# Half 0 projected by 32-column tiles and attention by 32-row tiles, with half 0's later chain placed earlier

### Which function is being tuned?

```python
x = _unfold_patches(inputs)                              # 64 patches of 256
g = _noisy_linear(x, W1_w, W1_b, W1_sw, W1_sb, eps_in1, eps_out1)
x = g * jnp.tanh(jax.nn.softplus(g)) * _noisy_linear(x, W2_w, W2_b, ...)
h = concat([cls_tok, x @ W3_w.T + W3_b + pos])           # 8 x 65 x 128
n = _layernorm(h)
Q = (n @ Wq.T + bq).reshape(B * 8, 65, 16)               # head g: rows 65g..65g+64 of the
K = (n @ Wk.T + bk).reshape(B * 8, 65, 16)               # 520 chunks of 16 channels
V = (n @ Wv.T + bv).reshape(B * 8, 65, 16)
attn = softmax(einsum('bqd,bkd->bqk', Q, K) * 16 ** -0.5)
ctx = einsum('bqk,bkd->bqd', attn, V).reshape(B, 65, 128)
h = h + layernorm(ctx @ Wo.T + bo + n) * gamma + beta
flat = _layernorm(_layernorm(h)) * ln_scale + ln_bias
# router on flat, then shared SwiGLU + top 2 of 4 experts of the chosen group
return h + out_shared + routed
```

### What does the change do?

Half 0's q, k and v are projected by matmuls of 32 output channels (16 of them zero) for each chunk and image, 96 in all, which write image i at partition 32i at once; VectorE adds the bias of q and k as it reorders them, and ScalarE reorders v, whose bias is added behind its transposes. Half 1 keeps the projection by three matmuls and the DMAs; GpSimd alone reorders it. A unit of the attention is four heads of two images. Its scores are eight matmuls over 32 partitions each; its context comes out already transposed, from 16 matmuls of 32 columns, eight of which sum the probabilities. The reciprocal is a logarithm and an exponential on ScalarE. The transposes of the context and their copies are gone. Half 0's attention output and norms lie in units 4 to 6. The matmuls on zeros (`keep_warm`) are placed anew, and half 1's patch gate comes straight behind half 0's.

```diff
-UG = 2
-UNIT = UG * HI
-UNITS = GROUPS // UG
+PART = GROUPS // 2
+UI = 2
+UNIT = UI * PART
+UNITS = GROUPS * HI // UNIT
...
-WARM_START = (1, 2)
-WARM_REGROUP = 1
 WARM_ROUTE = 2
-WARM_TAIL = 2
-WARM_UNIT = 128
+WARM_UNIT = 1
+WARM_CONTEXT = 5
...
+        def tile_bank(c):
+            return (2, 0, 5)[c]
+
+        def tiles(c, half, n=1):
+            b = tile_bank(c) + half
+            return PS[:, b:b + n, 0:HT].rearrange("p b (j t) -> p b j t", t=TOKENS)
+
+        def qkv_bank(c):
+            return (4, 7, 7)[c]
...
+        def score_banks(n):
+            return 2 if n == ALL_UNITS - 1 else UI * ((n + 1) % 2)
 
         def scores(n):
+            b = score_banks(n)
+            return PS[0:TOKENS, b:b + UI, 0:HT].rearrange("p i (g k) -> p i g k", k=TOKENS)
+
+
+        probTs = PS[0:TOKENS, 4:4 + UI, 0:HT].rearrange("p i (g k) -> p i g k", k=TOKENS)
+
+        CTX_BANK = 6
+
+        def context_rows(pair, i=0, n=UI):
+            return slice(64 * pair + 32 * i, 64 * pair + 32 * i + 32 * n)
+
+        def context(pair, i=0, n=UI):
+            return PS[context_rows(pair, i, n), CTX_BANK, 0:HT]
+
+        def denominator(pair, i=0, n=UI):
+            return PS[context_rows(1 - pair, i, n), CTX_BANK, 0:HT]
...
+            sp.wait_ge(s_qkv, 3)
+            sp.wait_ge(s_zero, 1)
+            for i in range(HI):
+                sp.dma_start(qkv_c[32 * i:32 * i + DH].rearrange("d j c t -> d j (c t)"),
+                             qkv_f[:, i].rearrange("p c t -> p (c t)")).then_inc(s_qkvc[i], 16)
             for h in range(HALVES):
                 for i in range(HI):
+                    sp.wait_ge(s_ctxn, h * UNITS + UNITS - 1 + i // UI)
                     sp.dma_start(ctx_f[:, h, i, :], ctx_c[32 * i:32 * i + DH, h]).then_inc(s_ctxf[h], 16)
...
+            pool.wait_ge(s_wqkvo, 16)
+            pool.wait_ge(s_wtile, 1)
+            nc.gpsimd.tensor_copy(wtile[:, :, :, 0:DH],
+                                  wqkvo_s[:, 0:3].rearrange("p c (d j) -> p c j d", j=CHUNKS)).then_inc(s_wtile, 1)
...
+            regrouped(pool)
+            nc.gpsimd.tensor_copy(*chunk_rows(q_l, 0)).then_inc(s_lq1, 1)
+            nc.gpsimd.tensor_copy(*chunk_rows(k_l, 1)).then_inc(s_lk1, 1)
+            nc.gpsimd.tensor_copy(*chunk_rows(v_l, 2)).then_inc(s_lv, 1)
...
             token_gate(0)
-            nc.scalar.preload_act_table_set("natural_log_exp_and_others")
+            token_gate(1)
...
             token_square(0)
+            nc.scalar.preload_act_table_set("natural_log_exp_and_others")
             norm_rstd(0, 0, var_bank(0))
-            nc.scalar.preload_act_table_set("mish")
-            qk_out(0)
-            token_gate(1)
-            nc.scalar.preload_act_table_set("natural_log_exp_and_others")
             token_square(1)
...
+            def qk_out(c):
+                col = (C_BQ, C_BK)[c]
+                act.wait_ge(s_qkv_mm, c + 1)
+                nc.scalar.activation(qkv_f[:, :, c], bank(qkv_bank(c), HT).rearrange("p (i t) -> p i t", i=HI),
+                                     ACT.Identity, bias=cols_s[:, col:col + 1]).then_inc(s_qkv, 1)
+
+            def value_tiles(half):
+                act.wait_ge(s_tile_mm[2], half + 1)
+                nc.scalar.copy(v_l[:, 0, :, half * HI:(half + 1) * HI].rearrange("p t j -> p j t"),
+                               tiles(2, half)[:, 0]).then_inc(s_lv, 1)
...
+            def unit_denominators(n):
+                pair = unit_place(n)[2] // UI
+                rows = context_rows(pair)
+                act.wait_ge(s_pv, n + 1)
+                nc.scalar.activation(lden[rows], denominator(pair), ACT.Ln).then_inc(s_lden, 1)
+                act.wait_ge(s_lden, n + 1)
+                if n >= 2:
+                    act.wait_ge(s_ctxn, n - 1)
+                nc.scalar.activation(rden[rows], lden[rows], ACT.Exp, scale=-1.0).then_inc(s_rden, 1)
...
+            value_tiles(0)
             act.wait_ge(s_cwo_mm, 1)
             nc.scalar.copy(cwo[:], bank(NORM_BANK, EMB)).then_inc(s_cwo, 1)
             nc.scalar.copy(cbo[:], PS[:, NORM_BANK, EMB:EMB + 1]).then_inc(s_cwo, 1)
+            value_tiles(1)
+            qk_out(0)
             unit_exp(0)
+            qk_out(1)
+            unit_copy(0)
+            unit_exp(1)
+            unit_denominators(0)
+            unit_copy(1)
+            unit_exp(2)
+            unit_denominators(1)
+            unit_copy(2)
+            unit_exp(3)
+            unit_denominators(2)
+            unit_copy(3)
+            unit_denominators(3)
+
+            values(0)
+            unit_exp(4)
+            values(1)
+            unit_copy(4)
+            unit_exp(5)
+            attended_square(0)
+            unit_denominators(4)
+            norm_rstd(1, 0, ln_var_bank(1, 0))
+            unit_copy(5)
+            unit_exp(6)
             hidden_square(0)
+            unit_denominators(5)
             norm_rstd(2, 0, ln_var_bank(2, 0), 1.0 + EPS)
+            unit_copy(6)
+            unit_exp(7)
+            unit_denominators(6)
+            unit_copy(7)
+            unit_denominators(7)
...
+            def tile_rows(c, tokens):
+                t, done = ((q_l, s_lq), (k_l, s_lk))[c]
+                n = tokens.stop - tokens.start
+                dve.wait_ge(s_tile_mm[c], 1)
+                nc.vector.tensor_tensor(
+                    t[:, 0, tokens].rearrange("p t (b j) -> p b j t", b=2), tiles(c, 0, 2)[:, :, :, tokens],
+                    cols_s[:, C_TILE + CHUNKS * c:C_TILE + CHUNKS * (c + 1)].rearrange("p (b j) -> p b j", b=2)
+                    .unsqueeze(3).to_broadcast([EMB, 2, HI, n]), ALU.add).then_inc(done, 1)
...
             gate_product(0)
             nc.vector.tensor_tensor(b3b[:], cols_s[:, C_B3:C_B3 + 1], cols_s[:, C_BETA:C_BETA + 1],
                                     ALU.add).then_inc(s_b3b, 1)
             residual_cls()
-            nc.vector.memset(qkv_c[:, 1], 0.0).then_inc(s_zero, 1)
             residual_tokens(0)
+            gate_product(1)
             norm_rows(0)
-            value_out(0)
-            gate_product(1)
             residual_tokens(1)
+            tile_rows(0, slice(0, SPLIT))
+            tile_rows(0, slice(SPLIT, TOKENS))
             norm_rows(1)
-            dve.wait_ge(s_zk, 1)
-            keys_of(dve, 0, 1, nc.vector.tensor_copy, s_lkd)
-            keys_of(dve, 0, 2, nc.vector.tensor_copy, s_lkd)
-            queries(0, slice(0, SPLIT))
-            value_out(1)
-            queries(0, slice(SPLIT, TOKENS))
+            tile_rows(1, slice(0, SPLIT))
+            tile_rows(1, slice(SPLIT, TOKENS))
...
             def context_norm(n):
-                h, u = n // UNITS, n % UNITS
+                h, part, i0 = unit_place(n)
+                pair = i0 // UI
+                rows = context_rows(pair)
+                t_mid, j_mid = PART * TOKENS // CHUNKS, PART * TOKENS % CHUNKS
                 dve.wait_ge(s_pv, n + 1)
-                nc.vector.reciprocal(rden[:, n % 2], pv[:, :, DH]).then_inc(s_rden, 1)
                 dve.wait_ge(s_rden, n + 1)
-                nc.vector.tensor_tensor(
-                    ctxn[:, h, UG * u:UG * u + UG, :, 0:DH],
-                    pv[:, :, 0:DH].rearrange("p (g i) d -> p g i d", g=UG),
-                    rden[:, n % 2].rearrange("p (g i) -> p g i", g=UG).unsqueeze(3)
-                    .to_broadcast([TOKENS, UG, HI, DH]), ALU.mult).then_inc(s_ctxn, 1)
+                if part == 0:
+                    edge, edge_j, whole, tokens = slice(t_mid * CHUNKS, HT), slice(0, j_mid), slice(0, t_mid * CHUNKS), slice(0, t_mid)
+                else:
+                    edge, edge_j, whole, tokens = (slice(0, CHUNKS - j_mid), slice(j_mid, CHUNKS), slice(CHUNKS - j_mid, HT),
+                                                   slice(t_mid + 1, TOKENS))
+                nc.vector.tensor_tensor(ctx_c[rows, h, edge_j, t_mid], context(pair)[:, edge], rden[rows, edge],
+                                        ALU.mult)
+                nc.vector.tensor_tensor(ctx_c[rows, h, :, tokens].rearrange("p j t -> p t j"),
+                                        context(pair)[:, whole].rearrange("p (t j) -> p t j", j=CHUNKS),
+                                        rden[rows, whole].rearrange("p (t j) -> p t j", j=CHUNKS),
+                                        ALU.mult).then_inc(s_ctxn, 1)
...
-            dve.wait_ge(s_zctx, 1)
             softmax_shift(0)
+            values(0)
             softmax_shift(1)
-            for n in range(ALL_UNITS):
-                if n + 2 < ALL_UNITS:
-                    softmax_shift(n + 2)
-                if n == 7:
-                    attended_rows(0)
-                    hidden_rows(0)
-                context_norm(n)
-
+            values(1)
+            softmax_shift(2)
+            context_norm(0)
+            value_out()
+            softmax_shift(3)
+            context_norm(1)
+            context_norm(2)
+            context_norm(3)
+
+            softmax_shift(4)
+            softmax_shift(5)
```

(151 more changed lines are left out.)

253 lines of the change are left out of this document (78 added, 175 removed).

### What did one profiled run look like?

The page is one execution under the profiler, slowest core; times in us unless marked ns, Lnnn a source line. Parts: engine busy times, 40 slices in busy tenths (PEclk is TensorE's granted clock), DMA queues, the critical chain, the costliest instruction groups (busy, mean ns, idle before and its releaser), DMA issues.

```text
span 89.0 us, 1461 instructions
## 1 busy us (share of the span) xinstructions
PE 78.4 (88%) x516; PEld 60.9 (68%) x516; DVE 52.1 (59%) x144; ACT 44.2 (50%) x89; POOL 17.5 (20%) x22
## 2 busy tenths in 40 slices
PE   4999698979979799979899979699999999699970
PEld 3778367548748489856886958377676888378850
DVE  4947662338786728537814248972365888694710
ACT  0854769768647673574346464739644272400000
POOL 7811492002349910000000000000523000000000
PEclk9999999999999999999999999999999999999999
DMA  1999900160270000001100002000000000010001
GB/s 21 327 388 419 401 7 0 44 135 1 61 118 7 0 0 4 7 4 30 30 0 0 7 0 45 15 0 0 0 0 0 7 0 0 0 60 0 0 0 60
DMA packets 4330, 4.89 MB, mean 55 GB/s; under 512 B 1634, under 2 KB 3426, under 8 KB 4196
## 3 DMA queue, kind: packets, MB, share of 16 engines
q1 hardware_dynamic: 3892, 4.19, 15.4%
q10 hardware_dynamic: 432, 0.62, 2.3%
HBM read 3.48 MB, written 0.27 MB: 42 GB/s over the span
## 4 chain that ended last, share of the span: by engine, by line
PE 53%; DVE 17%; ACT 10%; DMA 8%; SPq 4%; issue 4%; ACTq 0%; DVEq 0%
PE PS L1153 14%; DMA qkv_c<-qkv_f 8%; PE PS L909 5%; PE PS L1026 5%; SPq L348 4%; PE PS L1107 4%; PE PS L1005 3%; ACT lnv L461 3%; ACT rstd L464 2%; DVE mx L691 2%; DVE prob L696 2%; PE PS L954 2%; PE PS L1141 2%; PE PS L927 2%; PE PS L963 2%
## 5 line engine op out<-in xcount | busy, mean ns | idle before, releaser
L1153 PE MATMUL PS<-hsc,weo_s 128*128 128x260 f32 x56 | 14.0, 382 | 0.0
L832 DVE TENSOR_TENSOR hsc<-hid,PS 128x520 f32<-128x520 f32 x14 | 9.4, 692 | 4.5 <-PE PS L1141 4.5
L1153 PEld LDWEIGHTS PS<-hsc,weo_s 128*128 128x128 f32 x56 | 9.9, 190 | 2.0
L909 PE MATMUL PS<-zeros 128*128 128x256 f32 (+1 forms) x30 | 9.8, 457 | 1.2 <-DVE zeros L601 1.2
L1026 PEld LDWEIGHTS PS<-v,probT 65*65 65x65 f32 x128 | 8.5, 139 | 3.0 <-ACT probT L522 2.6
L1026 PE MATMUL PS<-v,probT 65*65 65x17 f32 x128 | 8.7, 210 | 1.0 <-ACT probT L522 1.0
L691 DVE TENSOR_REDUCE mx<-PS 65x8 f32<-65x520 f32 x8 | 5.6, 696 | 6.4 <-PE PS L1005 6.4
L402 POOL TENSOR_TENSOR hsp<-hid,cb_s 128x520 f32<-128x520 f32 x2 | 2.6, 1284 | 33.5 <-ACT cb_s L565 33.5
L1005 PE MATMUL PS<-k_l,q_l 128*65 128x260 f32 x32 | 8.4, 383 | 0.0
L909 PEld LDWEIGHTS PS<-zeros 128*128 128x128 f32 x30 | 6.8, 237 | 2.3 <-DVE zeros L601 1.2
L1107 PE MATMUL PS<-flat,win_s 128*128 128x260 f32 x32 | 7.9, 385 | 0.0
(11 more groups left out here) (147 smaller groups left out, 136.8 us busy)
## 6 DMA issues: line engine op xcount, KB each, us to landing
weo_s<-weo SPq DMA_DIRECT2D x1, 1024.0 KB, 7.3
qkv_c<-qkv_f SPq DMA_DIRECT2D x8, 97.5 KB, 3.5
wtok_s<-wtok SPq DMA_DIRECT2D x2, 256.0 KB, 3.7
win_s<-win SPq DMA_DIRECT2D x1, 512.0 KB, 5.4
ctx_f<-ctx_c SPq DMA_DIRECT2D x8, 32.5 KB, 2.1
out<-o_s SPq DMA_DIRECT2D x2, 130.0 KB, 1.8
x_s<-patches ACTq DMA_DIRECT2D x1, 256.0 KB, 3.1
x_s<-patches SPq DMA_DIRECT2D x1, 256.0 KB, 4.7
```

Source lines behind the costliest of these rows:

```text
L832: nc.vector.tensor_tensor(hsc[:, n % 3], hid[:, h, NK:PAIRS], bank(cb_bank(e), HT).unsqueeze(1).to_broadcast([EMB, NK, HT]), ALU.mult).the ...
L909: mm(bank(b, n), zeros[:, 0:EMB], zeros[:, 0:n], start=True, stop=True)
L1153: last = mm(bank(y_bank(h), HT), weo_s[:, e, k], src[:, k], start=False, stop=(e == EXPERTS - 1 and k == NK - 1))
```

### What were the times without the change?

| | before |
|---|---|
| median of 3 runs, us | 91.34 |
| the profiled execution, us | 90.78 |
| its span in the profile, us | 89.0 |
| PE busy | 78.4 us (88%) |
| PEld busy | 60.9 us (68%) |
| DVE busy | 52.1 us (59%) |
| ACT busy | 44.2 us (50%) |
| POOL busy | 17.5 us (20%) |
| granted TensorE clock | 1.00 |

### What did the forecast say?

The prediction took a chain of dependent steps as the bound, with no engine full where the change acts. Router matmul near 48.5, 4 us earlier, plus an unchanged 36.5 us to the end gave 87.3 us against 91.3, range 84.3 to 91.5.

### Did it help?

The edit cost 2.9% of the run time.

The changed kernel takes 93.96 us (median of four executions, 93.47 to 95.84) against 91.16 for the kernel before on the same chip. The ratio is 1.029, with a 95% interval of 1.021 to 1.036: slower, where 87.3 us was forecast. Some executions of every kernel here run slower, at a lower granted clock; the ratios leave them out, the medians hold them. The profiled execution took 94.13 us and has a span of 92.0.

The account below looks back on a forecast made before the run.

Parts of the forecast that it names:

- The tiles' own gain: Half 0, n to first scores: no regrouping transfers, four column tiles side by side; scores near 18 us, 4.5 us earlier.
- The rival: Small matmuls don't overlap: first scores at 26, contexts 2.2 us, end about 94 us; slower by over 2% had chance 0.13.
- I put them at about 24, landing near 30, and [...] half 1's first scores start at 32 to 33 us: Half 1's transfers, issued at 22.39 before, wait behind half 0's first context and division; scores start about where they did, 32.28.
- The start was taken as unchanged: Kernel's beginning: half 0's n normalized at 13.2 us, the figure of the kernel before.
- A unit then turns in about 3.2 us: Half 1's units: context, logarithm and exponential (0.48 for such an operation), division, next context; first context near 37, four units.
- Should be done by 44: Half 0's output and norms, before behind units 6 and 7, run inside units 4 to 6 and finish by 44 us.
- so that the last context sets the router: End of half 1's units: the last context, not half 0's chain, sets the router matmul, near 48.5, 4 us earlier.
- From there to the end I expect the same 36.5 us: From half 0's router matmul to the kernel's end: unchanged at 36.5 us.
- a price of 1 to 3 us in the wait for half 1's data: A fall of the granted clock while waiting for half 1's data would cost 1 to 3 us of the gain.

### Why was the prediction wrong?

It gave 87.3 us, faster; measured were 93.96, slower by 2.9%.

**The main cause is the switch between the halves.** The attention runs in eight units, 0 to 3 for half 0 and 4 to 7 for half 1. From unit 3's context matmuls to unit 4's the changed kernel takes 7.65 us, the kernel before 3.29. These 4.4 us take back what the tiles won between n and the first context, 4.3 us. Counted from the first scores of half 0 to the first of half 1 it is 16.24 us instead of 9.73. With q and k of half 1 sent on their own and unit 4's scores, maximum and subtraction placed ahead of unit 3's context and division, this stretch took 12.78 us and the stretch behind it grew by 0.2. That kernel, with matmuls on zeros that held the clock and the last scores two units ahead as well, took 88.42 us, a ratio to the kernel before of 0.972 (0.954 to 0.990); without the overlapped switch, but with those two, it took 90.84 and 91.07 at full clock.

- **The tiles' own gain was right.** The forecast put 4.8 us between n and the first scores, by column tiles that work side by side; it was 4.39. 64 records, which are 32 matmuls of 32 columns, took 1.11 us, 35 ns for one. By the rows here, one record of 260 columns takes about 0.22 us, so a full-width matmul of 65 columns would take some 0.11 us, and the gain is about 3x; both are estimates. The Trainium skill, in "TensorEngine Tiling (Array Packing)", section "Theoretical Speedup", gives up to 4x for a dimension of at most 32. This trace stays within that. The rival, that they don't overlap and the 80 ahead of the first scores take 11 us, gave 94 us and came near the measured time by luck: the 80 took 2.7 us (1.11 and 1.57).
- **The step that failed: "I put them at about 24, landing near 30, and [...] half 1's first scores start at 32 to 33 us".** Half 1's transfers were issued at 27.97, the last landed at 33.6, and the scores started at 36.01. From the issue on the forecast held (8.0 us to the scores, 8 to 9 forecast); it was the issue that came 4.0 us late. 1.8 of these are the first scores at 19.77 instead of 18, from the late start (next point). The other 2.2 are v's way: the forecast named its wait behind the first context and division, but gave it 6.0 us from the first scores, and it took 8.2. VectorE adds v's bias behind three units' maxima and subtractions and a division, and all four transfers wait for v, while q and k were ready at 23.3. The order then held back whatever came sooner: with v projected and its bias added earlier (97.78 us, for the clock fell as well) the transfers were issued at 25.08 and k was ready at 33.07, but unit 4's scores, left behind unit 3's context, started at 35.06, 1 us earlier than before. Moving the scores alone was not run; in the changed kernel they started 0.15 us behind the end of GpSimd's copy of k, so they could not have started sooner.
- **The start was taken as unchanged, and it was 2.2 us later** (n at 15.38 instead of 13.17). Some 1.1 us is a collision that the change made: GpSimd copies the tiled weights while VectorE adds the noisy weights, and two additions took 1.57 us instead of 0.49. With the copy held back (93.53 us) they took 0.49, and n started at 14.27; of two kernels whose matmuls of the noise took the same 1.45 us, the one with the collision reached n 1.1 us later. Another 0.7 are slow matmuls of the noise (1.79 us for four records against 1.13), which differ between the profiles. The rest of some 0.5 us lies between the gated product and n (4.0 us instead of 3.5), where half 1's matmuls now stand ahead.
- **"A unit then turns in about 3.2 us" was too short.** From context to context it was 3.9, 4.2 and 3.5 us in half 1, together 2.1 us more than forecast and 2.5 more than in the kernel before. Half 0's chain, brought forward, took two score banks, so the scores of a unit came behind the transposes of the one before. Putting the scores two ahead again (91.78 us) made the stretch 0.5 us shorter, moving the chain behind the next unit's maximum and subtraction (93.25 us) only 0.3. A unit's own path is not what sets the 3.9 us: half 0's units turn in 2.4 to 2.6, and in the kernel with the overlapped switch, where half 0's output and norms stand behind unit 5's context, half 1's first two turns were 2.9 us. This points to half 0's chain in the engines' orders; it was not changed alone there, so the cause stays open.
- **"Should be done by 44", "so that the last context sets the router", at 48.5.** The last context did set it: it started at 52.14, and the router matmul followed at 53.17, later than the 52.52 before. Half 0's chain wasn't done by 44: z was there at 43.5, but the second norm ended at 48.1, and its result was written at 52.6 behind unit 6's division. The forecast's own figures are loose here too: four turns of 3.2 us from 37 give 49.8, not 48.5.
- **"From there to the end I expect the same 36.5 us" failed as well.** From the router matmul to the end it took 38.8 us. 1.4 of the 2.3 us lie ahead of the first feed-forward matmul, which came 1.90 us behind the router matmul instead of 0.47: by the profile it waited for the last division, which ended at 54.92, and the forecast had no such wait. The other 0.9 lie behind it (36.93 us instead of 36.01). The granted clock, 1.00 before, was about 0.5, the lower of its two levels, from 48.5 to 58.5; with six matmuls on zeros more it stayed at 1.00 and this last stretch took 35.75. In all, the slow clock cost 1.8 us of the profiled execution, only 0.1 of them between the contexts of half 1's units, 0.5 from the last context to the feed-forward part and 1.2 behind it, and 1.0 us by the medians (92.92 against 93.96). The forecast named this as a price of 1 to 3 us in the wait for half 1's data; it came later, in units 5 to 7, behind a stretch in which TensorE had been busy 3.85 of 5.5 us. From unit 4's scores to the feed-forward part TensorE was busy 14.4 of 19.1 us, in the kernel before 19.0 of 20.7.

The sum against the forecast, in spans: it put the end at 85.0 us (48.5 and 36.5) and it came at 92.0. Of the 7.0 us, 3.5 are unit 4's scores at 36.0 instead of 32.5, 1.2 the way from there to the router matmul, and 2.3 the way from there to the end. The sum against the kernel before: 2.2 us late start, 4.3 won up to the first context, 1.5 won in half 0's units, 4.4 lost at the switch, 2.5 lost in half 1's units, 1.2 won between the last context and the feed-forward part, 0.9 lost behind it: 3.0 us more.

### What carries over to other kernels?

A step that gets shorter for one half helps only if the other half's work can follow: before counting its gain, find where each engine's written order lets the next half start, and whether the units still overlap across the seam. Move the consumer together with the producer: the transfer sent earlier by 2.9 us alone brought the scores forward by 1 us, both together shortened the stretch by 3.5 us. Cut the trace at work that keeps its place in the order in both kernels; here a cut at the scores showed half 1's units as 1.6 us faster, and a cut at the contexts showed them as 2.5 us slower. When matmuls become smaller, look again at TensorE's busy share and the granted clock over the whole stretch, not only in the waits that one had in mind.

### What did the runs show of the hardware?

- Two VectorE additions of two SBUF operands, 128x128 float32, took 0.49 us alone and 0.97 to 2.00 us while GpSimd copied 128x384 and then 128x1024 elements. The slowed addition did not end before the copy: in four traces the second of the two ended 0.13 to 0.14 us behind the end of GpSimd's 128x1024 copy (10.38 against 10.24 us in the changed kernel). A VectorE product with one operand in PSUM took 0.41 us beside the same copies. The Trainium skill, "GPSIMD Engine Reference", section "1. Specifications", says that the two engines share SBUF interfaces and that VectorE instructions with two SBUF inputs contend; this trace agrees.
- Filling idle time with matmuls that compute nothing made the profiled execution 1.8 us faster. With TensorE busy 3.85 of 5.5 us ahead of it, the granted clock was 0.51 over the next 10 us; with 5.28 of 5.5 it stayed at 1.00. In the kernel that projected half 1's v earlier, which had four such matmuls fewer at the switch, TensorE was busy 1.94 of 4.00 us, and the clock was 0.57 in the next 4 us and 0.50 in the 6 us after them, though TensorE was busy throughout those.
- The first matmuls don't run at the same speed in every profile: in seven kernels whose code is the same up to there, the four records of the noise took from 1.07 to 1.79 us.
